# GNN message layers: the picked destination rows go into the gather's buffer ahead, and the gather adds onto them

**Profile.** How to read it: one execution, slowest core, us unless ns; L and a number is a source line. 1 busy time by engine, 2 the same in 40 slices (tenths; PEclk the granted TensorE clock), 3 DMA queues, 4 the chain that set the end, 5 groups by cost and what they waited for, 6 DMA issues and landing times.

```text
span 3526.8 us, 58634 instructions
## 1 busy us (share of the span) xinstructions
PE 2184.3 (62%) x12330; PEld 1581.8 (45%) x12330; DVE 2031.7 (58%) x8365; ACT 970.8 (28%) x2444; POOL 2464.3 (70%) x2365
## 2 busy tenths in 40 slices
PE   5555555555655755555555555555776777777676
PEld 2344444444444334444444444443554555555455
DVE  5555555555555555555555555544666666666666
ACT  3222222222222322222222222232222222222221
POOL 0777777777777177777777777723777777777771
PEclk9666666666666866666666666675667666676766
DMA  4333333333333333333333333312222222222221
GB/s 137 104 103 102 103 102 102 103 101 103 103 102 103 108 99 103 103 103 102 103 102 103 103 103 103 103 34 55 54 54 53 55 52 54 53 54 54 53 59 41
DMA packets 232538, 302.52 MB, mean 86 GB/s; under 512 B 118786, under 2 KB 168804, under 8 KB 232518
## 3 DMA queue, kind: packets, MB, share of 16 engines
q0 software_dynamic: 100352, 257.05, 25.9%
q1 hardware_dynamic: 132166, 45.26, 5.2%
HBM read 279.16 MB, written 22.92 MB: 86 GB/s over the span
## 4 chain that ended last, share of the span: by engine, by line
POOL 59%; issue 31%; PE 4%; DVE 2%; DMA 2%; POOLq 1%; SPq 1%; ACT 1%; DVEq 0%; ACTq 0%
POOL rows_sb L421 59%; DMA Q_tab<-tabB 1%; PE psum_main L1060 1%; POOLq L426 1%; PE psum_main L1232 0%; SPq L278 0%; PE psum_main L1134 0%; PE psum_main L1156 0%; PE psum_main L1135 0%; PE scat L1087 0%; DVE xN L831 0%; PE psum_main L1233 0%; SPq L344 0%; DMA rows_sb<-A_tab,idx_st 0%; DMA B_tab<-tabB 0%
## 5 line engine op out<-in xcount | busy, mean ns | idle before, releaser
L421 POOL DMA_INDIRECT rows_sb<-A_tab,idx_st x1568 | 1657.0, 1057 | 559.5 <-issue 477.1
L421 POOL DMA_INDIRECT rows_sb<-X_tab,idx_st x784 | 786.4, 1003 | 317.1 <-issue 238.6
L764 DVE TENSOR_TENSOR pre<-rows_sb,psum_main 128x512 f32<-128x512 f32 x784 | 534.6, 686 | 720.7 <-DMA rows_sb<-A_tab,idx_st 707.3
L530 ACT ACTIVATE relu<-pre 128x256 f32<-128x256 f32 x784 | 327.0, 417 | 1198.2 <-DVE pre L764 1198.2
L1087 PE MATMUL scat<-relu,ohw 128*42 128x129 f32 x3136 | 624.7, 382 | 3.2 <-DVE ohw L756 3.2
L513 ACT COPY oht<-psum_main 126x512 bf16<-126x512 bf16 x588 | 315.7, 589 | 1025.8 <-PE psum_main L1072 991.8
L1087 PEld LDWEIGHTS scat<-relu,ohw 128*42 128x42 f32 x3136 | 519.2, 174 | 125.7 <-issue 78.7
L1095 PE MATMUL scat<-ident,ssum 42*128 42x42 f32 x294 | 81.3, 276 | 701.1 <-ACT ssum L521 696.4
L1079 PE MATMUL psum_main<-bwin,oht 126*128 126x256 bf16 x1568 | 367.7, 415 | 174.7 <-ACT oht L513 168.5
L1095 PEld LDWEIGHTS scat<-ident,ssum 42*128 42x128 f32 x294 | 48.3, 164 | 769.4 <-issue 762.2
L770 DVE SCALAR_TENSOR_TENSOR junk<-pre,attw 128x128 bf16<-128x128 f32 x1568 | 364.6, 290 | 0.0
(11 more groups left out here) (181 smaller groups left out, 1935.4 us busy)
## 6 DMA issues: line engine op xcount, KB each, us to landing
rows_sb<-A_tab,idx_st POOLq DMA_INDIRECT x1568
rows_sb<-X_tab,idx_st POOLq DMA_INDIRECT x784
bwin<-B_tab SPq DMA_DIRECT2D x588, 21.0 KB
B_tab<-tabB SPq DMA_DIRECT2D x52, 192.0 KB, 1.9
A_tab<-tabA SPq DMA_DIRECT2D x52, 128.0 KB, 1.7
idx_st<-in_idx SPq DMA_DIRECT2D x294, 4.0 KB
qwin<-Q_tab SPq DMA_DIRECT2D x294, 10.6 KB
Q_tab<-tabB SPq DMA_DIRECT2D x26, 96.8 KB, 3.9
```

The costliest lines, as they stand in the source:

```text
L421: nc.gpsimd.indirect_dma_start(row, None, tab, bass.IndirectOffsetOnAxis(ap=idx_st[:, u, t:t + 1], axis=0)).then_inc(gathered[u][t // 2], 16)
L530: nc.scalar.activation(relu[:, u, two, 0:D], pre[:, u, two, 0:D], ACT.Relu)
L764: v_.tensor_tensor(pre[:, u, 2 * q:2 * q + 2, :], arow[:, u, 2 * q:2 * q + 2, :], bg[q], ALU.add).then_inc(added[u][q], 1)
```

**Starting point.**

| | before |
|---|---|
| time, median of 3 runs | 3529.62 us |
| the profiled execution's span (the timed runs beside it: 3524.79 to 3530.2 us) | 3526.8 us |
| GpSimd busy over the span | 2464.3 us, 70% |
| VectorE busy | 2031.7 us, 58% |
| TensorE matmuls busy | 2184.3 us, 62% |
| ScalarE busy | 970.8 us, 28% |
| chain that ended last, by engine | GpSimd 59%, issue 31%, TensorE 4% |
| fetches of table A | 88.1 us to 2303.3 us after the span's start |
| granted TensorE clock, 100 to 1100 us | 0.66 of full speed |

**Reference program.**

```python
for _ in range(2):
    edge_feat = concatenate([h[src], h[dst]], -1)
    messages = relu(edge_feat @ msg_W1 + msg_b1) @ msg_W2 + msg_b2
    att = sigmoid(relu(edge_feat @ att_W1 + att_b1) @ att_W2 + att_b2)
    aggregated = segment_sum(messages * att, dst, N)
    h = mlp2(concatenate([h, aggregated], -1)) + h + global_repr
```

**Modification.**

`pre` goes, and with it VectorE's add. ScalarE copies each picked pair from PSUM into the gather's buffer `arow` (`lay`), one group ahead, and the indirect DMA has an add as its operation, so that it puts source row plus laid row into `arow`. The relu and the dot product read `arow`. A fetch now waits for `laid` instead of `added`. TensorE's step takes the scatter of the group before first, then the transposes and picks of the group to come; VectorE's step begins with the one-hot of the group to come.

```diff
@@ -130,7 +130,6 @@
         oh = sb("oh", [P, 2, TG, 3 * WIN], BF16)
         oht = sb("oht", [3 * WIN, 2, TG * P], BF16)
         mask = sb("mask", [WIN, 2, TG * P], BF16)
-        pre = sb("pre", [P, 2, TG, 2 * D])
         ohw = sb("ohw", [P, 2, TG, WIN])
         relu = sb("relu", [P, 2, TG, D + 1])
         junk = sb("junk", [P, TG, D + 1], BF16)
@@ -195,7 +194,7 @@
         gathered = sems("gathered", 2, PAIRS)
         oh_ready, ohp_ready, oht_ready, mask_ready = sems("oh_ready", 2), sems("ohp_ready", 2), sems("oht_ready", 2, 2), sem("mask_ready")
         picked, dotted = sems("picked", 2, PAIRS), sems("dotted", 2, PAIRS)
-        added = sems("added", 2, PAIRS)
+        laid = sems("laid", 2, PAIRS)
         wt_ready, ohw_ready, summed, sum_out, scat_done, merged = (sems(n, 2) for n in (
             "wt_ready", "ohw_ready", "summed", "sum_out", "scat_done", "merged"))
 
@@ -416,11 +415,12 @@
                     pool.wait_ge(a_out[w], (q + 1) * (uses(w) * 16) + 16)
                     pool.nop(nofuse=True)
 
-            def fetch(u, t, row, tab):
+            def fetch(u, t, row, tab, op=ALU.bypass):
 
                 nc.gpsimd.indirect_dma_start(
                     row, None, tab,
-                    bass.IndirectOffsetOnAxis(ap=idx_st[:, u, t:t + 1], axis=0)).then_inc(gathered[u][t // 2], 16)
+                    bass.IndirectOffsetOnAxis(ap=idx_st[:, u, t:t + 1], axis=0),
+                    compute_op=op).then_inc(gathered[u][t // 2], 16)
 
             def gather_a(p):
                 with pool.Fori(0, BODIES) as j:
@@ -430,9 +430,9 @@
                         pool.nop(nofuse=True)
                         for t in range(TG):
                             if t % 2 == 0:
-                                pool.wait_ge(added[u][t // 2], n)
+                                pool.wait_ge(laid[u][t // 2], n)
                                 pool.nop(nofuse=True)
-                            fetch(u, t, arow[:, u, t, :], A_tab)
+                            fetch(u, t, arow[:, u, t, :], A_tab, ALU.add)
 
             def gather_x(p):
                 def group(s, n):
@@ -521,22 +521,43 @@
                 nc.scalar.copy(ssum[:, u, :], scat[u][0:WIN, 0:D + 1]).then_inc(sum_out[u], 1)
 
             def message_pass(p):
+                def lay(u, n, q):
+
+                    act.wait_ge(picked[u][q], n)
+                    act.nop(nofuse=True)
+                    nc.scalar.copy(arow[:, u, 2 * q:2 * q + 2, :], bg[q]).then_inc(laid[u][q], 1)
+
+                def relu_of(u, n, q):
+                    two = slice(2 * q, 2 * q + 2)
+                    act.wait_ge(gathered[u][q], n * 32)
+                    act.nop(nofuse=True)
+                    nc.scalar.activation(relu[:, u, two, 0:D], arow[:, u, two, 0:D], ACT.Relu)
+
                 def step(g, s, n, m, k, prev, nxt):
                     u = s % 2
-                    for q in range(PAIRS):
-                        two = slice(2 * q, 2 * q + 2)
-                        act.wait_ge(added[u][q], n + 1)
-                        act.nop(nofuse=True)
-                        nc.scalar.activation(relu[:, u, two, 0:D], pre[:, u, two, 0:D], ACT.Relu)
-                        if q == PAIRS - 1 and prev:
-                            sums_out(1 - u, m)
                     if nxt:
                         transposed(1 - u, k, False)
+                        if prev:
+                            act.wait_ge(dotted[1 - u][PAIRS - 1], m)
+                            act.nop(nofuse=True)
+                        lay(1 - u, k, 0)
+                        lay(1 - u, k, 1)
+                    relu_of(u, n, 0)
+                    if nxt:
+                        lay(1 - u, k, 2)
+                        lay(1 - u, k, 3)
+                    relu_of(u, n, 1)
+                    if prev:
+                        sums_out(1 - u, m)
+                    relu_of(u, n, 2)
+                    relu_of(u, n, 3)
                     act.wait_ge(dotted[u][PAIRS - 1], n)
                     act.nop(nofuse=True)
                     nc.scalar.activation(wt[:, u, :], lg[:, u, :], ACT.Sigmoid, bias=attb[:, :]).then_inc(wt_ready[u], 1)
 
                 transposed(0, ticks(p, 0, 0), False)
+                for q in range(PAIRS):
+                    lay(0, ticks(p, 0, 0), q)
                 pipeline(act, p, step, lambda g, s, n: sums_out(s % 2, n))
 
             def update(l):
@@ -639,7 +660,7 @@
             v_.memset(ones16[:, :], 1.0)
             v_.memset(eps_c[:, :], EPS)
             v_.memset(relu[:, :, :, D:D + 1], 1.0).then_inc(const_done, 1)
-            for s in (added[0] + added[1], res_done, res_done):
+            for s in (res_done, res_done):
                 for one in s:
                     v.sem_inc(one, 1)
             for u in range(2):
@@ -758,16 +779,11 @@
                                  ).then_inc(ohw_ready[u], 1)
 
             def message_pass(p):
-                def add(u, n, q):
-                    v.wait_ge(picked[u][q], n)
+                def dot(u, n, q):
                     v.wait_ge(gathered[u][q], n * 32)
-                    v_.tensor_tensor(pre[:, u, 2 * q:2 * q + 2, :], arow[:, u, 2 * q:2 * q + 2, :], bg[q],
-                                     ALU.add).then_inc(added[u][q], 1)
-
-                def dot(u, n, q):
-                    v.wait_ge(added[u][q], n + 1)
+                    v.nop(nofuse=True)
                     for t in (2 * q, 2 * q + 1):
-                        ins = v_.scalar_tensor_tensor(out=junk[:, t, 0:D], in0=pre[:, u, t, D:2 * D], scalar=0.0,
+                        ins = v_.scalar_tensor_tensor(out=junk[:, t, 0:D], in0=arow[:, u, t, D:2 * D], scalar=0.0,
                                                       in1=attw[:, :], op0=ALU.max, op1=ALU.mult,
                                                       accum_out=lg[:, u, t:t + 1])
                     ins.then_inc(dotted[u][q], 1)
@@ -779,16 +795,12 @@
 
                 def step(g, s, n, m, k, prev, nxt):
                     u = s % 2
-                    add(u, n, 0)
-                    add(u, n, 1)
-                    dot(u, n, 0)
-                    add(u, n, 2)
-                    add(u, n, 3)
                     if nxt:
                         if prev:
                             v.wait_ge(ohw_ready[1 - u], m)
                             v.nop(nofuse=True)
                         one_hot(g + 1, 1 - u)
+                    dot(u, n, 0)
                     dot(u, n, 1)
                     dot(u, n, 2)
                     dot(u, n, 3)
@@ -1103,25 +1115,30 @@
                         pe.nop(nofuse=True)
                     pe.wait_ge(oht_ready[u][q // 2], n)
                     pe.nop(nofuse=True)
-                    pe.wait_ge(added[1 - u][q], m + 1)
+                    if m is not None:
+                        pe.wait_ge(laid[1 - u][q], m)
+                        pe.nop(nofuse=True)
                     pick(u, q, bank[q], bwin, 2 * D).then_inc(picked[u][q], 1)
 
                 def step(g, s, n, m, k, prev, nxt):
                     u = s % 2
                     before = relu[:, 1 - u, :, :]
-                    for q in range(PAIRS):
-                        rows(u, n, m, q)
                     if prev:
                         scatter(1 - u, m, before, range(TG))
-                        turn_sums(1 - u, m)
                     if nxt:
                         turn(1 - u, k)
+                        for q in range(PAIRS):
+                            rows(1 - u, k, n, q)
+                    if prev:
+                        turn_sums(1 - u, m)
 
                 def tail(g, s, n):
                     scatter(s % 2, n, relu[:, s % 2, :, :], range(TG))
                     turn_sums(s % 2, n)
 
                 turn(0, ticks(p, 0, 0))
+                for q in range(PAIRS):
+                    rows(0, ticks(p, 0, 0), None, q)
                 pipeline(pe, p, step, tail)
 
             def update(l):
```

**Estimate beforehand.** The prediction took a dependence loop of 11.5 us a group, 0.55 us above GpSimd's 10.93, as the bound: 108 us more, about 3640 us. With 20 us added for the adding fetch it gave 3660 us, range 3535 to 3950 us.

**Outcome.** Slower: a run takes 22.0% more time than it did.

The changed kernel took 4301.55 us (median of 4 runs, 4295.81 to 4303.96) against 3528.61 us for the kernel before in runs beside it (3524.79 to 3530.2): a ratio of 1.2199, 95% interval 1.2182 to 1.2215.

A forecast was written before the change was run, and what follows sets the result against it.

The forecast's parts named there:

- the side: Whole kernel: slower by over 0.2%, chance 0.84; within 0.2% had 0.10 and faster by over 0.2% had 0.06.
- GpSimd sets the pace: Message layers: GpSimd's fetches wait for nothing; a group of eight takes 10.93 us, 196 groups some 2140 us.
- the removed VectorE work is off the path: Message layers: the change takes away VectorE's add, off GpSimd's path, and no fetch; only less disturbed fetches could gain.
- The way to the other side: Message layers: shorter hand-overs, ScalarE's copies fitting in, a free adding fetch, fetches through sooner; 3510 to 3530 us.
- A loop over ScalarE, VectorE and TensorE of 11.5 us a group: Message layers: dependences around each group, 0.55 us above GpSimd's 10.93; GpSimd waits for `laid`, 108 us over 196 groups.
- The sum: Loop of a group: ScalarE 4.6 us, weighing 0.51, scatter 3.67, transposes 1.09, half copy 0.59, quarter of picks 0.47: 11.0 us.
- The adding fetch, which no row priced, taken at 20 us: Table A fetches: descriptor building may take GpSimd longer, unpriced; 20 us added to the likeliest case, range's upper end left wide.
- Its exchange rate: Adding fetches: past 70 ns longer the loop stops being the limit; each further 100 ns costs 1568 x 0.1 = 157 us.
- half a microsecond of estimated hand-overs: Loop of a group: some 0.5 us for hand-overs between engines, taking 11.0 us to 11.5 us.
- the adding transfers move more bytes, and hide behind the distance of one group: Table A gather's transfers: they move more bytes, which their distance of one group should hide; covered by the 20 us.

**Why the forecast had the side right and the size wrong.**

The main cause of the outcome is GpSimd's own time for an indirect DMA that adds. A fetch of 128 rows went from 1057 to 1547 ns on the mean (946 to 1545 at the median), 1568 times over, and those 768.8 us are all but 4 of the 773 us lost. The median has the price of the add, 599 ns a fetch or 939 us in all. The mean grew by less, since the kernel before lost 174 us of fetch time (1657.0 us less 1568 times the median) that the changed kernel does not lose: 156 us of it in fetches that started while VectorE's one-hot was running. With the add taken out of the changed kernel and nothing else touched, it took 3528.0 us against 3534.09 for the kernel before on the same chip; with the add put alone into the kernel before, 4322.0 us.

- **That GpSimd sets the pace and the removed VectorE work is off the path: right.** VectorE lost 438 us of work, and the kernel with everything but the add was only 0.24% faster than before (interval 0.12% to 0.36%). GpSimd's issue of fetches had no wait in it before that a lighter VectorE could have shortened. The way to the other side, with an adding fetch that is free and a time of 3510 to 3530 us, is what the plain gather shows: 3528.0 us. Only its condition on the add failed.
- **A loop over ScalarE, VectorE and TensorE of 11.5 us a group, above GpSimd's 10.93 and worth 108 us in all: wrong, the loop is shorter.** With the plain gather the time did not rise, and GpSimd waited for laid rows 1.8 us in 400. The sum gave ScalarE 4.6 us a group by adding the listed durations; in that run its own share was 3.84 us, since consecutive instructions overlap (a relu listed with 0.43 us is followed after 0.32). The rest, 6.9 us in the sum, took 6.09 us in one group and 7.05 in the next. The sum had taken the transposes at 1.09 us and the picks at 1.89, close to the second group's 1.11 and 1.87 us at a mean granted clock of 0.52 of full speed; in the first group, at 0.81, they took 0.67 and 1.10 us. So the loop closes in 9.9 to 10.9 us, at or under GpSimd's 10.93. Of the 130 us forecast as the loss 108 hung on this loop, so that the side came out right is in good part luck.
- **The adding fetch, which no row priced, taken at 20 us: this is the step that failed.** It cost 769 us. Its exchange rate was right (100 ns a fetch are 157 us; 490 ns gave 769), its size was not, and the range's upper end of 3950 us left room for less than 300 ns. An operation that multiplies by 1568 on the one engine without a spare moment, and that no row prices, deserved most of the range, not the smallest term of the sum. It was also weighed the wrong way round: the well-founded rows went into a loop with half a microsecond of estimated hand-overs, at the edge of mattering, while the unpriced term sat on the limit itself. What it measured is 599 ns a fetch at the median, 490 on the mean.
- **That the adding transfers move more bytes, and hide behind the distance of one group: the second is right, the first is not in the traces.** The gather's queue counts 257.05 MB in both kernels; what grew is the number of packets, now one a row, and the queue's share, from 25.9% to 38.9%. GpSimd did not wait for it: in the changed kernel it waited for laid rows 1.5 us in 500, and with the add on every second fetch the adding ones took 1.54 us and the plain ones between them 0.98 to 1.03 us. With rows half as long an adding fetch still took 1540 ns. Byte traffic is therefore not what the 600 ns are.

The Trainium skill, DMA: Bandwidth & Descriptors, section "SWDGE vs HWDGE vs iDMA", says that GpSimd composes the descriptors of its DMAs in software, and that accumulating during a DMA can be done from GpSimd only. The traces agree as far as they go: the adding gather is in the same software queue (q0), and its price shows up as time of GpSimd. That no other engine's queue could carry it rests on that page; no run here tried.

What stays open is what GpSimd does in the added time. With fetches of 64 rows, every second one adding, the extra was 447 ns, against 565 ns at 128 rows: by an estimate some 0.33 us are fixed and 1.8 ns go with each row, but that line has only two points. Since every adding fetch also has one packet a row, no run parts the price of the add from that of the packets.

**What to carry to other kernels.**

Work moved off an idle-enough engine into an "operation" of a DMA is not free if the engine that issues the DMA is the limit: here an add that cost VectorE 0.69 us for two tiles, off the path, came back as 2 x 0.49 us on the path. Before such a change, price one instruction of the new kind and multiply by its count on the limiting engine; where no row has that price, it is the widest term of the range. And when a loop over several engines is summed up, take start-to-start distances from a timeline, not listed durations, for instructions that run back to back, and TensorE's terms at the clock that the stretch was granted.

**What the runs showed of the hardware.**

An indirect fetch costs GpSimd by its kind, hardly by its size: plain, 946 ns at the median for 128 rows of 1 KB, 944 for 128 rows of 512 B, 957 for 64 rows of 1 KB (between adding ones); adding, 1545, 1540 and 1404 ns. The add also splits the traffic: the gather of table A has one packet for each of its 200704 rows after (the page counts just 200704 more packets under 2 KB, 369508 against 168804), and by the difference of the queue's totals (250880 - 100352 = 150528) 50176 before, four rows each. The number of packets alone is not seen to cost GpSimd time in plain fetches: by the same differences with the add on the attention layer's gather (100352 more packets under 2 KB, 188160 - 100352 = 87808 more in the queue), its plain fetches had 100352 - 87808 = 12544 packets, 16 a fetch where table A's have 32, and took 944 and 946 ns. Whether 128 packets would cost a plain fetch time is not shown.

A fetch is stretched when it starts while VectorE's one-hot, an instruction with two SBUF operands, is running. In the kernel before, one that did so took 1.73 us instead of 0.95:

```profile
600.33 0.95 POOL L421 DMA_INDIRECT rows_sb<-A_tab,idx_st  x1 [0.30 <-issue]
...
601.29 1.20 DVE L751 TENSOR_TENSOR oh<-iota,rel 128x1008 bf16<-128x1008 bf16 x1
...
601.58 1.73 POOL L421 DMA_INDIRECT rows_sb<-A_tab,idx_st  x1 [0.30 <-issue]
```

Over the whole trace 193 fetches of table A started within a one-hot; they took 1.63 to 1.94 us, and every one ended 0.81 to 0.83 us after the one-hot did, as if it had stood still until then. The 69 fetches that had started before their one-hot took 0.94 to 0.95 us. An adding fetch is not spared. In the changed kernel only two started within a one-hot, and they took 2.09 and 2.13 us:

```profile
111.98 1.21 DVE L772 TENSOR_TENSOR oh<-iota,rel 128x1008 bf16<-128x1008 bf16 x1 [0.24 <-DVE ohw L777]
112.48 2.13 POOL L420 DMA_INDIRECT rows_sb<-A_tab,idx_st  x1 [0.30 <-issue]
```

Nearly all the others had a start of some 0.3 us over their one-hot, like the fetch at 703.93 us, whose one-hot ran from 704.24 to 705.45 us, and took 1.54 us. So the mean (1547 ns) lies beside the median (1545) there, where the plain one's mean lay 111 ns over its median, and the mean grew by 490 ns and the median by 599. A start ahead of the one-hot is no full protection: with the add on every second fetch, the adding ones whose one-hot began 0.4 to 0.7 us behind their start took 1.60 to 1.87 us.

The Trainium skill, SBUF — State Buffer, section "Who interferes with whom", says that a VectorE instruction with two SBUF inputs contends with a GpSimd instruction that reads SBUF. The trace of the kernel before agrees, if the fetch's reading of its indices is that read: fetches that started within VectorE's add, which has one operand in PSUM, took at most 0.96 us (168 of them), and those that started within the weighing of the one-hot, with both in SBUF, 1.12 us at the median (23). The same section reports a probe in which this kind of VectorE instruction did not stall DMAs; for these indirect fetches the measurement decides. No run took the indices away.
